# Bands built in DRAM during the scan, and a reordered fusing and convolution stage

## The diff under test

The scan stage stores the line of taps to `line_dram` and spreads it in DRAM, with 24 transfers at the head of each of its four turns, into ready band matrices, one run of 1792 bytes for each partition. The convolution's stage loads a pair of bands with one transfer. The convolution's results lie in DRAM as channel, row, image, column: two stores of 1024 byte runs for each double pair instead of four of 256 byte runs, and the reads for the MLP have 256 byte runs. Seq is loaded ahead of x. Fusing leaves out the gate's bias, statistics are aggregated image by image, and the bias enters the batch's mean, its variance and a shift for each image. Three of x's eight halves are pooled between the statistics of the chunks, the others behind them.

```diff
+            def spread_bands(turn):
+                if turn == 0:
+                    sp.wait_ge(line_stored, BEGUN + 16)
+                for c in range(turn * BANDS_TURN, (turn + 1) * BANDS_TURN):
+                    line = bass.AP(line_dram.tensor, c * KSIZE * BAND, [(1, HEIGHT), (BAND, KSIZE), (1, HEIGHT)])
+                    sp.dma_start(band_dram[c].rearrange("y (d k) -> y d k", k=HEIGHT), line).then_inc(bands_stored, 16)
...
                     base = (l * PAIRS + pair) * CHUNKS
+                    spread_bands(l * PAIRS + pair)
                     step(base, l, pair, 0, (l, pair, 2), before, False)
...
+X_AFTER = (15, 21, 27)
+BANDS_TURN = CH // (LAYERS * PAIRS)
...
             def load_band(p):
-                for c2 in range(2):
-                    lo = c2 * HEIGHT
-                    line = bass.AP(band_dram.tensor, (2 * p + c2) * KSIZE * BAND,
-                                   [(1, HEIGHT), (BAND, KSIZE), (1, HEIGHT)])
-                    sp.dma_start(band[lo:lo + HEIGHT, p % T_RING, :, :], line).then_inc(band_in[p % T_RING], 16)
+                sp.dma_start(band[:, p % T_RING, :, :].rearrange("p d k -> p (d k)"),
+                             band_dram[2 * p:2 * p + 2].rearrange("c y n -> (c y) n")).then_inc(band_in[p % T_RING], 16)
...
-                sp.dma_start(cb[i % LOADS], conv_dram[b, :, k * GT:(k + 1) * GT].rearrange("c (j n) -> c j n", n=N)
+                sp.dma_start(straight(cb[i % LOADS]), conv_dram[:, k * GROWS:(k + 1) * GROWS, b, :]
                              ).then_inc(cb_in[i % LOADS], 16)
...
+            for h in range(SEQ_RING):
+                load_seq(h)
             for h in range(HALVES):
                 sp.dma_start(x1[:, h * HALF:(h + 1) * HALF], half_of(g["x"], h)).then_inc(x_in[h], 16)
-            for h in range(SEQ_RING):
-                load_seq(h)
+                if h + SEQ_RING - 1 in range(SEQ_RING, HALVES):
+                    sp.wait_ge(S["fuse_ready"], BEGUN + (HALF // N) * h)
+                    load_seq(h + SEQ_RING - 1)
             for p in range(T_RING):
                 load_band(p)
-            for h in range(SEQ_RING, HALVES):
-                sp.wait_ge(S["fuse_ready"], BEGUN + (HALF // N) * (h - SEQ_RING + 1))
-                load_seq(h)
...
-                fn(fused[:, n * N:(n + 1) * N], wide_ps[0:CH, n % FUSE_RING, :], ACT.Identity,
-                   bias=gbias[:, b:b + 1]).then_inc(S["fused_ready"], 1)
+                fn(fused[:, n * N:(n + 1) * N], wide_ps[0:CH, n % FUSE_RING, :], ACT.Copy).then_inc(S["fused_ready"], 1)
...
-                fn(part, part, ACT.Identity, scale=scale[:], bias=shift[:]).then_inc(S["scaled_done"], 1)
+                fn(part, part, ACT.Identity, scale=scale[:], bias=shifts[:, h // 2:h // 2 + 1]).then_inc(S["scaled_done"], 1)
...
-                for i in range(2):
-                    for h in range(2):
-                        act.dma_start(conv_dram[:, 4 * q + 2 * h + i, :].rearrange("b (y w) -> y b w", w=WIDTH),
-                                      rows[h * HEIGHT:(h + 1) * HEIGHT, 2 * q + i, :, :]).then_inc(S["conv_stored"], 16)
+                for h in range(2):
+                    act.dma_start(conv_dram[4 * q + 2 * h:4 * q + 2 * h + 2].rearrange("c y b w -> y c (b w)"),
+                                  rows[h * HEIGHT:(h + 1) * HEIGHT, 2 * q:2 * q + 2, :, :].rearrange("y c b w -> y c (b w)")
+                                  ).then_inc(S["conv_stored"], 16)
...
+            for n in range(ALL):
+                dve.wait_ge(S["fused_ready"], BEGUN + n + 1)
+                nc.vector.bn_stats(stats[:, n, :], fused[:, n * N:(n + 1) * N]).then_inc(S["bn_done"], 1)
+                if n in X_AFTER: pool_x(X_AFTER.index(n))
+            for h in range(len(X_AFTER), HALVES):
+                pool_x(h)
...
-            nc.vector.bn_aggr(mv[:], stats[:]).then_inc(S["bn_aggr"], 1)
+            for b in range(BATCH):
+                nc.vector.bn_aggr(mv[:, b, :], stats[:, b * CHUNKS:(b + 1) * CHUNKS, :]).then_inc(S["bn_image"], 1)
+            dve.wait_ge(S["gbias_ready"], BEGUN + 1)
+            tt(means[:], mv[:, :, 0], gbias[:], ALU.add).then_inc(S["bn_means"], 1)
...
+            ts(shifts[:], gbias[:], scale[:], shift[:], ALU.mult, ALU.add).then_inc(S["bn_shift"], 1)
```

More of the change, by code:

```diff
@@ L144, in part_consts, with mamba_stage @@
     return {"head_mask": head_mask, "ident": ident, "sel": sel, "sel2": sel2.reshape(SPLIT, -1), "keep": keep}
-def mamba_stage(nc, take, g, seq, bc_rows, conv_weights, band_dram):
+def mamba_stage(nc, take, g, seq, bc_rows, conv_weights, line_dram, band_dram):
     ctx = ExitStack()
@@ L223, in mamba_stage @@
          skip_ready, y_gated, proj_ready, out_added, centre_ready,
-         conv_weights_in, line_zero, line_ready, line_stored) = [sem("m_" + n) for n in (
+         conv_weights_in, line_zero, line_ready, line_stored, bands_stored) = [sem("m_" + n) for n in (
              "consts_in sel_in front_w_in taps_in scan_w_in fills_done sel_ready a_exp a_ready x_in xr_in stored "
@@ L232, in mamba_stage @@
              "skip_ready y_gated proj_ready out_added centre_ready "
-             "conv_weights_in line_zero line_ready line_stored").split()]
+             "conv_weights_in line_zero line_ready line_stored bands_stored").split()]
         STEPS_L = STEPS // LAYERS
@@ L354, in _ @@
             sp.wait_ge(line_ready, BEGUN + 1)
-            sp.dma_start(band_dram, tap_line.rearrange("c d k -> c (d k)")).then_inc(line_stored, 16)
+            sp.dma_start(line_dram, tap_line.rearrange("c d k -> c (d k)")).then_inc(line_stored, 16)
             store_bc(0)
@@ L380, in _ @@
             sp.wait_ge(conv_weights_in, BEGUN + 16 * conv_weights.loads)
+            sp.wait_ge(bands_stored, BEGUN + 16 * CH)
         def steps(eng, start, chunk, drain):
@@ L1016, in fuse_conv_stage @@
         stats = sb("stats", [CH, ALL, 6])
-        mv = sb("mv", [CH, 2])
+        mv = sb("mv", [CH, BATCH, 2])
+        means = sb("means", [CH, BATCH])
+        sum_mean = sb("sum_mean", [CH, 1])
+        sum_var = sb("sum_var", [CH, 1])
+        apart = sb("apart", [CH, BATCH])
+        spread = sb("spread", [CH, BATCH])
+        shifts = sb("shifts", [CH, BATCH])
         lnv = sb("lnv", [CH, 1])
@@ L1048, in fuse_conv_stage @@
         names = ("ident_in ready0 transposed w_ready x_summed pooled_ready gp_ready gate_ready gb_ready gbias_ready "
+                 "bn_image bn_means bn_mean bn_apart bn_spread bn_whole "
                  "fuse_ready fused_ready bn_done bn_aggr bn_log bn_rstd bn_scale bn_tmp bn_shift scaled_done x1_ready "
@@ L1139, in _ @@
                     load_band(2 * q + T_RING + 1)
-            sp.wait_ge(S["conv_stored"], BEGUN + 16 * CH)
+            sp.wait_ge(S["conv_stored"], BEGUN + 32 * DOUBLES)
             for i in range(LOADS):
@@ L1163, in _ @@
             pe.wait_ge(S["w_ready"], BEGUN + 1)
[L1164 to L1167, removed]
             for n in range(ALL):
@@ L1177, in _ @@
                    start=True, stop=True).then_inc(S["fuse_ready"], 1)
+            pe.wait_ge(S["pooled_ready"], BEGUN + 1)
+            mm(stat_ps[0:CH, 0, 0:BATCH], fus_t[:, 2, :], pooled[:], start=True, stop=True).then_inc(S["gp_ready"], 1)
+            pe.wait_ge(S["gate_ready"], BEGUN + 1)
+            mm(stat_ps[0:CH, 1, 0:BATCH], fus_t[:, 1, :], gate[:], start=True, stop=True).then_inc(S["gb_ready"], 1)
             def convolve(q):
@@ L1183, in convolve @@
                 for p in (2 * q, 2 * q + 1):
-                    pe.wait_ge(band_in[p % T_RING], BEGUN + 32 * (p // T_RING + 1))
+                    pe.wait_ge(band_in[p % T_RING], BEGUN + 16 * (p // T_RING + 1))
                 if q < 2:
@@ L1249, in _ @@
             fn(fus_t[:], fc2_ps[0:CH, 0, 0:3 * CH].rearrange("p (a c) -> p a c", c=CH), ACT.Copy).then_inc(S["w_ready"], 1)
+            for n in range(ALL):
+                act.wait_ge(S["fuse_ready"], BEGUN + n + 1)
+                fn(fused[:, n * N:(n + 1) * N], wide_ps[0:CH, n % FUSE_RING, :], ACT.Copy).then_inc(S["fused_ready"], 1)
+            nc.scalar.preload_act_table_set(EXP_LN)
             act.wait_ge(S["gp_ready"], BEGUN + 1)
@@ L1253, in _ @@
             fn(gbias[:], stat_ps[0:CH, 1, 0:BATCH], ACT.Identity, bias=V["fus_b"]).then_inc(S["gbias_ready"], 1)
[L1254 to L1257, removed]
-                fn(fused[:, n * N:(n + 1) * N], wide_ps[0:CH, n % FUSE_RING, :], ACT.Identity,
-                   bias=gbias[:, b:b + 1]).then_inc(S["fused_ready"], 1)
-            nc.scalar.preload_act_table_set(EXP_LN)
             act.wait_ge(S["bn_aggr"], BEGUN + 1)
-            fn(lnv[:], mv[:, 1:2], ACT.Ln, bias=eps_c[0:CH, :]).then_inc(S["bn_log"], 1)
+            fn(lnv[:], sum_var[:], ACT.Ln, scale=1.0 / BATCH, bias=eps_c[0:CH, :]).then_inc(S["bn_log"], 1)
             act.wait_ge(S["bn_log"], BEGUN + 1)
@@ L1336, in _ @@
         def _(dve):
-            tt, ts = nc.vector.tensor_tensor, nc.vector.tensor_scalar
```

(35 more changed lines are left out.)

## The program it belongs to

```python
# layer 0, after two Mamba blocks: seq -> mamba_out (4, 96, 64, 64)
gp = relu(x.mean((2, 3)) @ gp_w.T + gp_b)                 # one value per image and channel
gfull = broadcast_to(gp[:, :, None, None], (b, c, h, w))
cat = concatenate([mamba_out, gfull], axis=1)
out = einsum('oc,bchw->bohw', fus_w, cat) + fus_b[None, :, None, None]
mu = out.mean((0, 2, 3)); var = out.var((0, 2, 3))
out = (out - mu) * rsqrt(var + EPS) * bn_g + bn_b
x1 = out + x
# layer 1
h = conv(x1, conv_w, 7 x 7, padding 3, one filter per channel) + conv_b
# then layer norm over channels, MLP with GELU, layer scale, + x1
```

## Where the time went without the edit

| what | us |
|---|---|
| median of three runs | 3786.5 |
| the profiled execution's own time | 3788.14 |
| its span | 3786.3 |
| first instruction of the second stage (VectorE) | 2889.5 |
| first fusing matmul | 2921.5 |
| last batch statistics start | 2962.1 |
| first matmul of the convolution | 2995.2 |
| last result of the convolution taken from PSUM | 3100.8 |
| first matmul of the MLP's layer norm | 3111.2 |

### Profiler output for the unedited kernel

How to read it: one execution, slowest core, us unless ns; L and a number is a source line. 1 busy time by engine, 2 the same in 40 slices (tenths; PEclk the granted TensorE clock), 3 DMA queues, 4 the chain that set the end, 5 groups by cost and what they waited for, 6 DMA issues and landing times. The chain is left out here.

```text
span 3786.3 us, 47989 instructions
## 1 busy us (share of the span) xinstructions
PE 3268.6 (86%) x11285; PEld 1439.8 (38%) x11285; DVE 3062.0 (81%) x4490; ACT 2311.4 (61%) x3702; POOL 2970.3 (78%) x1638
## 2 busy tenths in 40 slices
PE   5999999899999998999989999999984569977776
PEld 1333333333333333333333333333331243446665
DVE  3989999999999989999999999998994402229996
ACT  4666666666666666666665666666651318856676
POOL 2999999999999998999999999999992000039995
PEclk8999999999999999999999999999997779989998
DMA  4666667766666666676676666666676782330001
GB/s 143 204 214 205 211 213 215 216 221 214 217 218 212 207 222 197 210 217 210 213 221 211 220 219 209 211 208 214 203 218 148 178 183 75 86 93 2 1 27 43
DMA packets 241114, 676.88 MB, mean 179 GB/s; under 512 B 119574, under 2 KB 120664, under 8 KB 189304
## 3 DMA queue, kind: packets, MB, share of 16 engines
q1 hardware_dynamic: 214744, 668.04, 57.6%
q10 hardware_dynamic: 26112, 6.30, 0.8%
HBM read 631.95 MB, written 42.29 MB: 178 GB/s over the span
## 5 line engine op out<-in xcount | busy, mean ns | idle before, releaser
L921 POOL TENSOR_TENSOR m_c_sb<-m_hs,m_c_sb 128x1024 f32<-128x1024 f32 x768 | 1795.4, 2359 | 145.1 <-DVE m_hs L822 94.3
L496 PE MATMUL m_y_ps<-m_c_sb,m_ident 128*128 128x512 f32 x3072 | 1520.9, 610 | 0.0
L822 DVE TENSOR_TENSOR_SCAN m_hs<-m_da,m_carry,m_b_ps 128x512 f32<-128x512 f32 x960 | 1191.0, 1261 | 5.6 <-DVE m_b_ps L807 4.5
L496 PEld LDWEIGHTS m_y_ps<-m_c_sb,m_ident 128*128 128x128 f32 x3072 | 595.7, 197 | 666.9 <-issue 603.8
L807 DVE TENSOR_TENSOR m_b_ps<-m_du,m_b_ps 128x512 f32<-128x512 f32 x960 | 645.1, 675 | 202.5 <-PE m_b_ps L510 200.4
L822 DVE TENSOR_TENSOR_SCAN m_hs<-m_b_ps,m_carry,m_inflow 128x512 f32<-128x512 f32 x576 | 727.0, 1262 | 4.1 <-issue 3.9
L890 POOL TENSOR_TENSOR m_inflow<-m_du,m_inflow 128x1024 f32<-128x1024 f32 x288 | 680.4, 2363 | 31.8 <-DMA m_inflow<-bc_rows 31.8
L697 ACT ACTIVATE m_da<-m_delta,m_scan_w 128x512 f32<-128x512 f32 x960 | 645.2, 710 | 2.2 <-DVE m_delta L760 0.2
L697 ACT ACTIVATE m_b_ps<-m_delta,m_scan_w 128x512 f32<-128x512 f32 x576 | 388.9, 682 | 332.2 <-DVE m_hs L822 332.2
L1904 POOL TENSOR_SCALAR t_hn<-t_tok,t_mv,t_r 128x96 f32<-128x96 f32 x256 | 181.4, 718 | 518.6 <-ACT t_r L1736 518.6
L510 PE MATMUL m_b_ps<-m_b_parts,m_sel 96*128 96x512 bf16 x960 | 380.4, 397 | 239.6 <-DVE m_hs L822 232.5
(11 more groups left out here) (182 smaller groups left out, 4031.8 us busy)
## 6 DMA issues: line engine op xcount, KB each, us to landing
m_c_sb<-bc_rows SPq DMA_DIRECT2D x256, 1024.0 KB, 4.7
m_c_sb<-bc_rows SPq DMA_DIRECT2D x256, 512.0 KB, 6.1
m_inflow<-bc_rows SPq DMA_DIRECT2D x192, 512.0 KB, 5.9
m_inflow<-bc_rows SPq DMA_DIRECT2D x192, 256.0 KB, 7.0
seq<-m_xr SPq DMA_DIRECT2D x32, 384.0 KB, 7.4
c_band<-band_dram SPq DMA_DIRECT2D x96, 112.0 KB, 3.7
m_xa<-in_x SPq DMA_DIRECT2D x16, 384.0 KB, 6.4
m_xr<-in_x SPq DMA_DIRECT2D x16, 384.0 KB, 5.8
```

The costliest lines, as they stand in the source:

```text
L496: last = mm(y_ps[:], ident[:], c_sb[:, QUAD * (q % C_RING) + slot, :], start=False, stop=(s == QUADS_T - 1 and slot == QUAD - 1))
L822: nc.vector.tensor_tensor_scan(hs[:, u % RING, :], factor, inflow_of, carry[:, u:u + 1], ALU.mult, ALU.add).then_inc(h_ready, 1)
L921: nc.gpsimd.tensor_tensor(c_sb[:, slot + i:slot + i + 2, :], hs[:, u % RING:u % RING + 2, :], c_sb[:, slot + i:slot + i + 2, :], ALU.mult) ...
```

## On the chip

The edit saved 1.0% of the run time.

The changed kernel takes 3748.75 us (median of four runs, 3743.41 to 3750.57), against 3788.07 us for the kernel before on the same chip. The ratio is 0.9896, with a 95% interval of 0.9884 to 0.9908, so the kernel is about 39 us faster. The profiled execution took 3749.3 us and has a span of 3747.4 us, 38.9 us less than before.

| place | before | after | difference |
|---|---|---|---|
| first VectorE instruction of the second stage | 2889.46 | 2890.60 | +1.1 |
| last small operation of the shift | 2964.82 | 2951.39 | -13.4 |
| first matmul of the convolution | 2995.19 | 2981.63 | -13.6 |
| last result taken from PSUM | 3100.34 | 3065.84 | -34.5 |
| first read of results for the MLP issued | 3107.23 | 3070.27 | -37.0 |

A forecast was written before the change was run, and what follows sets the result against it. The prediction took the convolution to be held by its transfers, DMA engines 98% busy. Gains of 14, 23 and 2 us less 1 make 38; 3786.5 - 38 + 4 for the bursts = 3752.5 us, range 3734 to 3782.

The forecast's parts named there:

- the second term: Convolution: bands in 1792 and results in 1024 byte runs cut some 93 us of DMA time to 73; 82 instead of 105 us, 23 less.
- Fusing: Before the convolution: with the scan's output loaded first, 16 halves take 50 us, small operations 8; shift at 2951, 14 us less.
- End of the stage: End of the convolution's stage: half as many result stores end it 2 us sooner.
- Reads of the results in short runs: MLP's reads of the results in 256 byte runs, beside 13.7 us of MLP work a group, give 1 us back.
- The bursts in the scan: Head of SyncE's queue in the scan: four bursts of 24 DRAM copies, charged 1 us a turn, 4 in all.
- the loads run 36 us ahead: Scan: loads run five quads, 36 us, ahead of use; less some 6 us of landing, that hides 30 us of burst.

## Afterwards

### Why the prediction was right, and where its reasons were not

The forecast was 3752 us, between 3734 and 3782, and 3748.75 us were measured. The total holds, and the sizes of its large terms; the mechanism given for the largest did not, so that the number came near is in part luck.

**The main cause.** The kernel is 39 us faster, and 21 of these come from the convolution (105.2 to 84.2 us), about 14 from fusing (shift ready at 2951.4 for 2964.8 us), 2.5 from the end of the stage. In the convolution it is the number of transfers on SyncE's queue, as a pair of bands is now loaded with one transfer instead of two: with two transfers of the same long runs for each pair of bands it took 97.7 us and the kernel 3762.8, while the DMA engines were at a share of 0.84 and the queue issued 24 transfers without a gap every 17.4 to 17.6 us. With one transfer in short runs of 256 bytes it took 87.2 us. Of the 20.9 us, 14.6 are waits of TensorE that are gone, and 6.3 are its matmuls at a higher granted clock, 0.94 for 0.87 on average.

**The step that failed** is the second term, the convolution's: that longer runs cut some 93 us of DMA time to 73, and so give 23 us. The size was near (20.9), the reason was wrong. The forecast named both the DMA share of 98% and the queue's 12 us for 16 band loads, and its sum used the first. Long runs alone, at one transfer each, are worth 2.9 us in the traces and 5.7 between the medians; traces of the same convolution differ by 4 us (80.3 to 84.2). Long results show nothing inside the convolution (84.0 us with the old stores). With the old bands and the new stores the DMA share fell from 0.98 to 0.90 and the convolution still took 104.4 us. By the forecast's reasoning, long runs in two transfers would have been forecast as fast as in one, and that misses by 13.5 us. The Trainium skill, page "DMA: Bandwidth & Descriptors", section "Rules for kernel authors", advises one transfer over 128 partitions rather than two to disjoint halves, since both halves go over all 16 engines; this case's runs agree, 84.2 us against 97.7.

**Fusing.** The forecast had the shift at 2951 by 16 halves of 3.13 us and 8 us of small work; it came at 2951.4. The sum is right to a microsecond: the last half arrived at 2944.6 instead of 2942, and what follows it took 7.1 us instead of 8. It overlooked that half of this gain has a second source: with the old order put back only 7.5 us came back, since the new band transfers no longer hold up the last two halves of the scan's output by 7.4 us. With the old bands and the new order the shift still came 14.0 us sooner, so this second source adds next to nothing to the new order.

**End of the stage.** 2 us were forecast; 2.5 us lie between the traces, and 2.8 us between the changed kernel and the one with the old stores.

**Reads of the results in short runs.** 1 us was charged. From the issue of the first read to the first subtraction of the layer norm it took 7.8 us before and 7.4 after, and from there to the token stage 243.9 and 243.5: they cost nothing.

**The bursts in the scan.** 4 us were charged; alone on the kernel before they cost nothing (3786.8 against 3787.2 us, ratio 0.999 to 1.001). The reasoning failed in two places. It held that the loads run 36 us ahead and hide 30 us of burst. But the rows of B that GpSimd multiplies are loaded only 15.3 us ahead where it was read off, so bursts of 17.5 to 18.1 us made it wait 4.2, 9.1 and 5.1 us. And such a wait was taken to cost the kernel something. But after the first of them GpSimd had caught up in 32 us, and over the scan its waits for these rows grew by 18.3 us while its other waits shrank by 17.7, 9.0 of them waits for VectorE. That those other waits take the loss up is read from the two traces, not tried by itself.

The terms sum as 13.6 to the first matmul of the convolution, 20.9 for it, 2.5 to the first read, 0.8 to the token stage and 1.1 in it: 38.9 us. The last 1.9 have no cause that was looked for. The forecast's net gain was 34 us. The charges of 4 and 1 us that did not arise, these 1.9 us and 0.5 at the stage's end are on one side, 2.1 in the convolution and 0.4 in fusing on the other, and they make up the difference of 4.9 us.

### What to carry to other kernels

Where a stage waits for loads, look at the queue's own timeline before the packets: a queue that issues without a gap, at nearly the same time per transfer for different sizes, points to the count of transfers, and there merging two into one helped more than longer runs. A gapless queue alone is no such sign: in fusing it took 2.8 us for a band load of 224 KB in long runs and 4.8 us for one in short runs. A DMA share near one is no proof that the engines set the pace: take packets off them and see whether the time moves. Two gains that both take away the same wait are not added: undo each alone and see how much comes back.

### What the runs showed of the hardware that was not expected

- In the convolution a transfer on SyncE's queue takes about as long to issue for quite different contents: 0.69 to 0.76 us for 112 KB in 64 packets of 1792 bytes, 0.69 to 0.82 us for 112 KB in 448 packets, 0.58 to 0.88 us for 224 KB in 128 packets, and 1.0 to 1.1 us for 224 KB in 896 packets. With nothing else in flight the eight row loads ahead of the convolution took 4.24 us, 0.53 us each. Why it is 0.7 and not 0.5 while ScalarE issues stores was not tried. In fusing, behind the loads of x and seq, the same four kinds took 1.9, 2.6, 2.8 and 4.8 us each.
- The DMA share goes by the time that packets take: at shares of 0.98, 1.05 and 1.03 the engines moved 217, 259 and 300 GB/s. The Trainium skill, page "DMA: Bandwidth & Descriptors", section "Specifications", gives 512 bytes as the least transfer for the full rate; the middle figure, with bands and rows in 256 byte runs, against the last one, with rows alone in them, points the same way, but in the convolution it cost only some 3 to 6 us of 84.
- 96 copies from DRAM to DRAM, 24 at a time at the head of a queue that feeds the scan, cost it nothing that can be measured over ten runs, though GpSimd and VectorE are busy over 90% of the scan and GpSimd waited for its rows.
